# Four transformer blocks on eight cores: another order of q's, k's and v's projections, splits and loads ahead of two attentions

**Profiler page.** How to read it: one execution, slowest core, us unless ns; L and a number is a source line. 1 busy time by engine, 2 the same in 40 slices (tenths; PEclk the granted TensorE clock), 3 DMA queues, 4 the chain that set the end, 5 groups by cost and what they waited for, 6 DMA issues and landing times. The chain is left out here.

```text
span 390.6 us, 7250 instructions; the slowest of 8 cores (387.1 to 390.6 us)
## 1 busy us (share of the span) xinstructions
PE 345.9 (89%) x2686; PEld 279.4 (72%) x2686; DVE 262.0 (67%) x615; ACT 215.3 (55%) x448; POOL 162.0 (41%) x250
## 2 busy tenths in 40 slices
PE   6889999897899999899957999999899958888776
PEld 5787768886777766598956767765699946555576
DVE  0853288856989776377466997874477729899542
ACT  4294254431567568745533665768546218979252
POOL 2699264300079007653100285009360249993020
PEclk9899999999999999999989999999999996999999
DMA  6999039935562000000093432000000494000000
GB/s 179 320 357 305 15 65 204 215 82 149 138 216 83 3 1 2 2 0 3 10 234 81 146 125 81 3 0 4 2 5 2 97 268 144 3 0 2 2 1 27
DMA packets 14375, 34.87 MB, mean 89 GB/s; under 512 B 1802, under 2 KB 10731, under 8 KB 12284
## 3 DMA queue, kind: packets, MB, share of 16 engines
q1 hardware_dynamic: 13988, 34.08, 31.6%
q10 hardware_dynamic: 352, 0.33, 0.4%
HBM read 26.60 MB, written 0.28 MB: 69 GB/s over the span
## 5 line engine op out<-in xcount | busy, mean ns | idle before, releaser
L1234 ACT ACTIVATE probsT<-ps 128x512 f32<-128x512 f32 x128 | 73.6, 599 | 35.7 <-PE ps L886 32.3
L525 POOL TENSOR_TENSOR rstd<-veps,neg_half 128x2 f32<-128x2 f32 x15 | 10.6, 704 | 139.4 <-DVE veps L1457 119.3
L886 PE MATMUL ps<-q_ring,k_ring 128*128 128x256 f32 x256 | 55.0, 298 | 3.0 <-ACT probsT L1234 1.8
L886 PEld LDWEIGHTS ps<-q_ring,k_ring 128*128 128x128 f32 x256 | 41.9, 189 | 14.3 <-ACT probsT L1234 7.3
L1586 DVE TENSOR_REDUCE neg_max<-ps 128x1 f32<-128x512 f32 x64 | 41.5, 684 | 9.8 <-PE ps L836 9.4
L555 POOL TENSOR_TENSOR w_lo<-w,w_hi 128x256 fp32r<-128x256 f32 x64 | 47.9, 781 | 0.0
L1294 ACT ACTIVATE hid_hi<-ps,vec 128x256 fp32r<-128x256 f32 x56 | 26.6, 476 | 31.3 <-PE ps L1058 31.1
L1576 DVE TENSOR_REDUCE neg_part<-ps 128x2 f32<-128x512 f32 x64 | 39.8, 682 | 6.0 <-PE ps L828 6.0
L1715 DVE TENSOR_TENSOR hid_lo<-ps,hid_hi 128x256 fp32r<-128x256 f32 x56 | 23.2, 421 | 21.9 <-ACT ps L1295 21.9
L828 PE MATMUL ps<-k_ring,q_ring 125*128 125x256 f32 x128 | 28.3, 318 | 8.4 <-issue 5.5
L899 PE MATMUL ps<-probsT,v_aug 128*32 128x256 f32 x512 | 34.3, 385 | 0.0
(11 more groups left out here) (165 smaller groups left out, 839.1 us busy)
## 6 DMA issues: line engine op xcount, KB each, us to landing
w<-in_w SPq DMA_DIRECT2D x8, 1024.0 KB, 6.8
q_ring<-stage SPq DMA_DIRECT2D x15, 256.0 KB, 3.9
ada_rest<-in_ada_w SPq DMA_DIRECT2D x1, 3584.0 KB, 26.4
w_qkv<-in_wqkv SPq DMA_DIRECT2D x4, 768.0 KB, 6.8
k_ring<-stage SPq DMA_DIRECT2D x11, 256.0 KB, 4.1
q_ring<-zeros_ones SPq DMA_DIRECT2D x5, 512.0 KB, 10.0
k_ring<-zeros_ones SPq DMA_DIRECT2D x5, 512.0 KB, 20.1
rows<-in_rows SPq DMA_DIRECT2D x1, 1152.0 KB, 14.4
```

The lines of the kernel that those rows point to most:

```text
L886: last = mm(ps[:, TS[u % 2], NC * j:NC * (j + 1)], k_ring[:, k_head(l, i), P * kt:P * (kt + 1)], q_ring[:, c, i, :], start=True, stop=True)
L1234: A(probsT[:, prob_tile(u), :], ps[:, TS[u % 2], :], ACT.Exp).then_inc(S["exp_done"], 1)
```

**Old kernel.**

- median of 3 runs: 394.17 us (393.67 to 395.06)
- the profiled execution's own time: 392.44 us
- span of its slowest core: 390.6 us (387.1 to 390.6 over the cores)
- TensorE matmuls busy: 345.9 us (89%)
- VectorE busy: 262.0 us (67%)
- ScalarE busy: 215.3 us (55%)
- GpSimd busy: 162.0 us (41%)
- mean granted clock of that core: 0.982

**Reference program.**

```
# block 1: 16 heads of q on 4 heads of k and v
h = _ln(x) * (1.0 + sc1) + sh1
q, k, v = h @ wq.T, h @ wk.T, h @ wv.T
a = softmax(einsum("bqgrh,bkgh->bgrqk", q, k) / sqrt(16))
x = x + g1 * (einsum("bgrqk,bkgh->bqgrh", a, v) @ wo.T)
h = _ln(x) * (1.0 + sc2) + sh2
x = x + g2 * _mlp(h)
# block 2: 16 heads
h = _ln(x, w, b) * (1 + sc_msa) + sh_msa
q, k, v = (h @ w_qkv + b_qkv) * gamma_qkv
x = x + gamma1 * g_msa * gamma_attn_out * (softmax(q k.T / 4) v @ w_proj + b_proj)
x = x + gamma2 * g_mlp * mlp(h2)
```

**Patch.** In block 1 VectorE splits q of the first chunk ahead of scaling z, and ScalarE's queue issues one of that q's three loads. TensorE forms all four early peaks in one go, behind some warming matmuls, then projects q of the second chunk, and projects its v before the peak of step 3 of the attention. In block 2 TensorE projects k, q and v of the second chunk in one run, and the four early peaks follow; q of the first chunk is biased before the normed second chunk is rounded, and split between the two halves of `norm_mod`. In both blocks q's second chunk is split by VectorE at step 3 of the attention, when the first eight maxima are done, and its third row is loaded behind the first shift row; three warming matmuls stand at step 8. Block 3 shares the functions, but its order stays. The weights, the arithmetic and the number of peaks and scores stay the same.

```diff
--- before.py
+++ after.py
@@ -93,7 +93,7 @@
 for first in range(0, HALF, GM):
     HALVES_ORDER += [(1, m) for m in range(first, first + GM)]
     HALVES_ORDER += [(0, m) for m in range(first + EARLY, min(first + EARLY + GM, HALF))]
-EARLY_BEFORE = (2,)
+V1_AT = GM - 1
 LEAD = 8
 LAG_TURN = 2
 LAGV = 4
@@ -101,6 +101,8 @@
 EXTRA_AT = tuple(LEAD + n for n in (1, 5, 9, 13, 21, 29))
 NORM_AT = 3
 WARM = (16, 8, 3, 3, 1, 0, 8, 5)
+WARM_PEAKS = 3
+WARM_SHIFT = 3
 WARM_LAST = 12
 LAG3V = NT - 1
 LAGM = 3
@@ -446,8 +448,10 @@
                     sp.wait_ge(S[ready], seq(l, c))
                     sp.dma_start(ring_rows(k_ring, r)[:, 0:heads, toks(c)].bitcast(F32), k_parts(l, part, c)).then_inc(k_loaded[c], 16)
 
-            def load_q(l, c):
+            def load_q(l, c, rows):
                 for r, part, ready in ((0, 0, "q_rounded"), (1, 0, "q_rounded"), (2, 1, "q_split")):
+                    if r not in rows:
+                        continue
                     sp.wait_ge(S[ready], seq(l, c))
                     sp.dma_start(ring_rows(q_ring, r)[:, c, :, :].bitcast(F32), q_parts(part, c)).then_inc(q_loaded[c], 16)
 
@@ -489,10 +493,10 @@
                     sp.dma_start(k_ring[SHIFT_ROW:P, :, :].bitcast(F32),
                                  mask_scr.unsqueeze(1).broadcast_to([1, H, N])).then_inc(S["mask_loaded"], 16)
                 load_k(l, 0)
-                load_q(l, 0)
+                load_q(l, 0, (0, 2) if l == 1 else (0, 1, 2))
                 load_k(l, 1)
                 if l < LAST:
-                    load_q(l, 1)
+                    load_q(l, 1, (0, 1))
                 if l == 1:
 
                     sp.dma_start(dist[:], dist_in).then_inc(S["ld_dist"], 16)
@@ -502,6 +506,8 @@
                     loads.append(lambda: load_qkv(l + 1))
                     for gg in range(2 * G):
                         spread_shift(l, gg)
+                        if gg == 0:
+                            load_q(l, 1, (2,))
                         if gg < len(loads):
                             loads[gg]()
                 else:
@@ -950,11 +956,14 @@
                     last.then_inc(S["proj_done"], 1)
 
             def attention(l):
-                early_peaks(l, EARLY - sum(EARLY_BEFORE))
                 pe.wait_ge(k_loaded[1], 48 * l)
                 for s in range(STEPS):
                     if GM <= s < LEAD:
                         keep_warm(TS[1], 1)
+                    elif s == LEAD:
+                        keep_warm(TS[1], WARM_SHIFT)
+                    if s == V1_AT and l == 1:
+                        project_v(l, 1)
                     for p in range(peaks_before(s), peaks_before(s + 1)):
                         peak(l, p)
                     u = s - LEAD
@@ -1132,10 +1141,15 @@
                 project_v(l, 0)
                 keep_warm(PK[0], WARM[4])
                 project_k(l, 1)
+                if l == 2:
+                    project_q(l, 1)
+                if l != 1:
+                    project_v(l, 1)
                 if l < LAST:
-                    early_peaks(l, EARLY_BEFORE[0])
+                    keep_warm(PK[0], WARM_PEAKS)
+                    early_peaks(l, EARLY)
+                if l == 1:
                     project_q(l, 1)
-                project_v(l, 1)
                 if l < LAST:
                     attention(l)
                     mlp(l, 0)
@@ -1201,6 +1215,11 @@
             def round_q(l, c):
                 if c < chunks(l):
                     round_part(l, c, 0, Q_BANK[c], "q", HEAD_SCALE if l == 1 else -HEAD_SCALE)
+
+            def load_q_again(l, c):
+
+                act.wait_ge(S["q_rounded"], seq(l, c))
+                act.dma_start(ring_rows(q_ring, 1)[:, c, :, :].bitcast(F32), q_parts(0, c)).then_inc(q_loaded[c], 16)
 
             def bias_q(l, c):
                 if c < chunks(l):
@@ -1334,8 +1353,10 @@
             for l in range(1, L):
                 round_k(l, 0)
                 round_q(l, 0)
+                if l == 1:
+                    load_q_again(l, 0)
+                bias_q(l, 0)
                 round_normed(l, 0, 1)
-                bias_q(l, 0)
                 round_k(l, 1)
                 round_q(l, 1)
                 bias_q(l, 1)
@@ -1465,7 +1486,7 @@
                         last = TSC(z[:, i, :], x[:, i, :], mv[:, i, 0:1], rstd[:, i:i + 1], ALU.subtract, ALU.mult)
                 last.then_inc(S["z_ready"], 1)
 
-            def norm_mod(l, which, c):
+            def norm_mod(l, which, c, between=None):
 
                 n = norm(l, which, c)
                 dve.wait_ge(S["zt_ready"], n)
@@ -1476,6 +1497,8 @@
                 for t in range(DT):
                     TSC(hf[:, t, :], ps[:, norm_bank(l, which, c), NC * t:NC * (t + 1)], par[:, l, a, t:t + 1], par[:, l, b, t:t + 1],
                         ALU.mult, ALU.add).then_inc(S["hf_ready"], 1)
+                if between:
+                    between()
                 for t in range(DT):
                     dve.wait_ge(S["h_rounded"], 2 * (n - 1) + t + 1)
                     last = TT(h_lo[:, c, t, :], hf[:, t, :], h_hi[:, c, t, :], ALU.subtract)
@@ -1637,11 +1660,12 @@
                     TT(even, even, o, ALU.add).then_inc(S["out_joined"], 1)
 
             def attention(l):
-                early_max(l, EARLY - sum(EARLY_BEFORE))
+                early_max(l, EARLY)
                 for s in range(STEPS):
                     for p in range(peaks_before(s), peaks_before(s + 1)):
                         peak_max(l, p)
                     if s == V_AT:
+                        split_q(l, 1)
                         store_values(l, 1)
                     for gg in DTR_AT:
                         if s == DTR_AT[gg]:
@@ -1781,19 +1805,16 @@
                 norm_stats(l, 0, 1)
                 if l != 2:
                     split_k(l, 0)
+                if l == 1:
+                    split_q(l, 0)
                 norm_scale(l, 0, 1)
                 if l == 2:
                     split_k(l, 0)
-                else:
+                elif l == LAST:
                     split_q(l, 0)
-                norm_mod(l, 0, 1)
-                if l == 2:
-                    split_q(l, 0)
+                norm_mod(l, 0, 1, (lambda: split_q(l, 0)) if l == 2 else None)
                 store_values(l, 0)
                 split_k(l, 1)
-                if l < LAST:
-                    early_max(l, EARLY_BEFORE[0])
-                split_q(l, 1)
                 if l < LAST:
                     attention(l)
                     mlp(l, 0)
```

**Predicted.** The prediction took a chain of projecting, rounding, splitting and storing q or k, then maxima, to bound the kernel ahead of each attention. Block 1's 1.6 us plus block 2's 3.6 make 5.2, less 0.5: 389.5 us, between 387.3 and 392.2.

**After the run.** The edit saved 0.65% of the run time.

The changed kernel takes 391.97 us (median of 20 runs, 389.19 to 396.32) against 395.18 us (also of 20) for the kernel before. The ratio is 0.9935, with a 95% interval of 0.9918 to 0.9953: 2.6 us faster by the ratio (the two medians differ by 3.2), where 4.7 us (389.5) had been forecast. The profiled execution is that of core 0, the slowest, whereas the rows of before were those of core 2; so core 2 is shown as well where core 0 is not typical.

A forecast was written before the change was run, and what follows sets the result against it.

The forecast's parts named there:

- this queue: Block 1, first shift row: it may queue behind dist's load, one reason to count 1.6 of 2.1 us at the first scores.
- q's later split: Block 1, behind the first eight maxima: 0.7 us more for VectorE, one reason to count 1.6 of 2.1 us.
- a late row or a lost interleaving: Both blocks: a deduction of 0.5 us from the summed gain of 5.2 us.
- TensorE idling into the half clock: Start of both attentions, if q's last row or k's second chunk lands late: gain eaten, 395.8 us; no chance of its own.
- the first peaks: Block 1: they move from 91.84 to about 91.0 us, with q's split about 0.7 us earlier and shorter issuing.
- called hidden: Block 1: z, and k's second chunk behind it, come some 0.7 us later, at no cost to the gain.
- the 2.1 forecast: Block 1: the first eight maxima are joined at about 97.2 us and not 99.3, 2.1 us earlier.
- One run of projections: Block 2: q is rounded by about 201.5 us, not 207.1, without ScalarE's wait of 5.69 us.
- The next maxima: Block 2, behind q's split and v's storing: they start near 210.3 us instead of 213.88, a gain of 3.6 us.
- k's second chunk: its landing: Block 2: estimated at 205 us; the other four early maxima follow and end near 208, not 212.4.
- q's last row: Block 2: loaded behind the shift row, it should land before the fifth scores need it.

**Why the prediction had the direction right and the gain too large.**

**Stated outright.** The forecast was 389.5 us, a gain of 4.7 us; measured were 2.6. With block 2's new order alone the kernel took 0.9939 of the time before, a gain of 2.4 us; with block 1's alone 1.0014, none. What swallowed block 1's gain was the load of dist, a table of 512 KB that block 3 uses, in the same DMA queue. Block 1's first shift row, 4 KB, is issued 1.3 us earlier and so only 2.3 us behind that load, where it was 3.9 us behind it, and its scores start 2.7 to 5.4 us after its issue instead of 1.9. With only dist's load moved behind the fourth shift row, the changed kernel took 0.9839 of the time before, 6.3 us less. The same move in the kernel before changed nothing (0.9998).

**Block 1, the shift row behind dist's load: the step that failed.** The prediction named this queue. It took 0.5 us off for it together with q's later split ("of 2.1 us I count 1.6 at the first scores"), and another 0.5 of the whole sum for a late row or a lost interleaving. The median of the first scores went from 17.7 to 18.4 us after k's first load: not 1.6 us gained but 0.7 lost. The trace of before held the warning. On its core 2:

```profile
96.57 0.61 SPq L498 DMA_DIRECT2D dist<-in_dist  x1
...
100.47 0.67 SPq L458 DMA_DIRECT2D q_ring<-shift  x1
```

```profile
DMA to landing us min/median/max: 5.8/5.8/5.8
```

The second fence is dist's load, landed at 102.4, the moment at which the first scores started; there, and on core 0, an earlier row had nothing to win while that load was on its way. On the other cores the load had landed 0.3 to 2.5 us ahead of the scores. In the changed kernel the load itself also landed later, 18.7 us after k's first load (median over the cores) instead of 17.4; it was issued 0.3 us later (12.2 and 11.9) and took longer. The profile of the changed kernel on core 0:

```profile
DMA to landing us min/median/max: 7.3/7.3/7.3
```

That is dist's load, issued at 97.40 and so landed at 104.7; the scores that need the shift row began at 105.10. On the eight cores the first scores started between 0.9 us before and 0.4 us after the moment at which dist's load had landed. The Trainium skill, *DMA: Bandwidth & Descriptors*, "Queues, rings and completion order", says that each DMA engine consumes descriptors in ring order, and that a DMA's semaphore increment lands only after every earlier write of that engine. Both loads are issued by SyncE here, and the trace of core 0 agrees, with 5.4 us from issue to use 2.3 us behind the load and 1.9 with the load moved away. That the row was used up to 0.9 us before the load had landed shows that it need not wait for the load's very last part on every engine. That it was the order in the queue, and not the load on the DMA engines as such, is argued from this and not shown by a run of its own.

**Block 1, the clock.** The prediction named TensorE idling into the half clock as what could turn the result. Behind the shift row it did so on four of eight cores of the profiled execution: after 3.5 us of idling on core 0 the granted clock was 0.50 from 106 to 110 us, a pair of scores took 0.63 us and not 0.40, and the fifth shift row went out at 48.9 us instead of 42.6. (Some 2 us of this had been lost ahead of the first shift row, issued at 16.5 us there and not at the median of 14.5: from 88 to 94 us the clock of that core was at 0.50 as well.) The slowest core sets the time, so this cost more than the median tells. The mean core span, over 24 and 19 executions, fell from 390.3 to 386.4 us, by 3.9, but the slowest core stood 3.4 us above that mean where it had stood 2.4. With dist's load moved it stood 1.5 above a mean of 384.7, over four executions: of what that move gives, 1.6 us come from the mean core and 1.9 from the slowest core standing nearer to it.

**Block 1, the first peaks.** They were to come from 7.2 to about 6.3 us after k's first load, because q's split comes ahead of z. q's split did come 0.7 us earlier (on core 2 at 1.7 and not 2.4 us), but the peaks came at 7.0 to 8.3. TensorE had idled 1.49 us just ahead of them in the kernel before; now it is busy there. The projection of k's second chunk, which stands ahead of them as it always did and whose delay had been called hidden, starts 0.5 us later on core 2, and three warming passes of 0.83 us together follow it. The shift row was still issued 1.3 us earlier, of the 2.1 forecast, since the four early maxima run together.

**Block 2: the mechanism was right, its size a little off.** One run of projections frees ScalarE of its wait of 5.69 us, and the maxima no longer pause for q. The next maxima were to start 3.6 us earlier and did so by 2.8; the fifth shift row went out 2.6 us earlier. The step that was mis-sized is k's second chunk: its landing was put at 205 us and the peaks that need it started at 206.31, at a point of the block that lies 0.9 us later than forecast with the 0.4 us of difference in its start counted out. q's last row, loaded behind the shift row, was forecast not to hold up the fifth scores, and it did not. The forecast did not name what the clock did here. In the kernel before, TensorE idled 4.05 us ahead of the first peaks, and q's projection behind them ran at the half clock; in the changed kernel it fills that gap at the full clock. On core 2, before and changed:

```profile
203.35 0.63 PE L724 MATMUL ps<-h_hi,wqkv_hi 128*128 128x256 f32 x2
```

```profile
198.74 0.40 PE L730 MATMUL ps<-h_hi,wqkv_hi 128*128 128x256 f32 x2
```

The half clock now comes behind the wait of 1.64 us for k's second chunk: on all eight cores the mean clock from 12 to 20 us after k's first load is 0.61 to 0.86, where it was 0.92 to 1.00.

**Block 3, not foreseen and not explained.** In the changed kernel the first scores of block 3 start 12.3 us after k's first load and not 13.4, with the same instructions at nearly the same distances ahead of them; the loads land sooner. Of core 4, before (k's first load at 307.76; the slowest loads of q and k land 6.8 and 6.5 us after issue) and changed (307.80; 4.9 and 5.4 us):

```profile
321.03 0.93 PE L985 MATMUL ps<-k_ring,q_ring 128*128 128x512 f32 x3 [2.68 <-issue]
```

```profile
320.02 0.94 PE L994 MATMUL ps<-k_ring,q_ring 128*128 128x512 f32 x3 [1.64 <-issue]
```

It is 12.2 to 12.7 with dist's load moved as well, but 13.5 to 13.7 with block 2 changed alone and 13.2 to 13.6 with block 1 changed alone. It accounts for 1.1 us of the 1.7 by which the mean core gained more with the whole change (3.9) than with the single blocks together (2.2 and 0.0). What makes these loads faster only when both blocks are changed was not tried and stays open. A part of the 6.3 us with dist's load moved is this gain too, and not block 1's. And it was luck for the forecast: without this gain, which it did not count, the measured 391.97 us would have lain further still from 389.5.

**What to carry to other kernels.**

Before moving a small transfer forward, look at what lies ahead of it in its queue and when that lands: an early issue behind a large load can be worth nothing, as here, and whatever nobody needs soon (here dist, used two blocks later) belongs behind it. If a chain's last link already ends in the same moment as an unrelated load, treat that load as the next bound, not as noise to take half a microsecond off for. And with eight cores the time is that of the unluckiest one: a wait that is only sometimes long enough to lose the clock costs more than its median.

**What the runs showed of the hardware that was not expected.**

A row of 4 KB took 1.88 to 1.92 us from its issue to the first use on all eight cores when a load of 512 KB had been issued 3.9 us earlier or more, 1.88 to 1.91 us with that load moved away, and 2.67 to 5.41 us when it had been issued 2.3 us earlier. Which cores lose the clock is not settled by the length of the wait alone: in the kernel with block 1 changed alone, 3.84 us from issue to use left it at 1.00, and in the changed kernel 3.58 us on core 5 went with a mean of 0.83 over the ten microseconds behind the issue.
